# A four-layer graph network on one core: additions of features placed between the widened tiles, and both weight halves made inside the aggregation's blocks

## The diff under test

GpSimd adds one tile of `x_plus_h` behind each tile that it widens in the first aggregation, where it added up to four behind each block. The two pairs of weight halves swap places. ScalarE makes the high halves behind its sixth tile (j = 8) of the blocks k = 2 and k = 3, not behind their last one, and waits for 5 and 9 added tiles, not for all 10. VectorE makes both low halves at the end of its part of block k = 2, where it made one behind block k = 3's product with the degrees and the other after the loop.

```diff
-        w_pair = [[region(G + 5000 + 1024 * (2 * i + j), [KD, D], F16) for j in range(2)] for i in range(2)]
+        w_pair = [[region(G + 5000 + 1024 * (2 * (1 - i) + j), [KD, D], F16) for j in range(2)] for i in range(2)]
...
+            def x_plus_h(t):
+
+                pool.wait_ge(S["h_made"], t + 1)
+                pool.tensor_tensor(x_nm[0:ROWS, t, :], x_nm[0:ROWS, t, :], h32[0][t][0:ROWS, :], ALU.add).then_inc(S["x_plus_h"], 1)
+
             def widen(l, k):
 
-                for j in BY_POOL:
+                for i, j in enumerate(BY_POOL):
                     n = TILES * (l * KD + k) + j
                     if n == BY_POOL[1]:
                         pool.wait_ge(S["counts_turn_read"], 3 * TILES)
                     after(pool, "cT_used", n - QUAD + 1)
                     pool.tensor_copy(cntT_16[l][n % QUAD][0:ROWS, :], cntT[0:ROWS, j, :]).then_inc(S["cP_wide"], 1)
+                    if l == 0 and len(BY_POOL) * k + i < TILES:
+                        x_plus_h(len(BY_POOL) * k + i)
...
             for k in range(KD):
                 widen(0, k)
-                for t in range(4 * k, min(4 * k + 4, TILES)):
-                    pool.wait_ge(S["h_made"], t + 1)
-                    pool.tensor_tensor(x_nm[0:ROWS, t, :], x_nm[0:ROWS, t, :], h32[0][t][0:ROWS, :], ALU.add).then_inc(S["x_plus_h"], 1)
...
                         if l == 0 and k >= 1 and j == BY_ACT[3]:
                             agg_upper(k - 1)
+                        if l == 0 and k >= 2 and j == BY_ACT[5]:
+                            if k == 2:
+                                act.wait_ge(S["fit_set"], 1)
+                            act.wait_ge(S["x_plus_h"], (HEAD_HALF, TILES - 1)[k - 2])
+                            weights_first(3 - k)
...
-                    if l == 0 and k >= 2:
-                        if k == 2:
-                            act.wait_ge(S["fit_set"], 1)
-                            act.wait_ge(S["x_plus_h"], TILES)
-                        weights_first(3 - k)
...
             act.wait_ge(S["vec_in"], 16 * 10)
+            act.wait_ge(S["x_plus_h"], TILES)
...
-                if k == KD - 1:
-                    weights_rest(1)
                 dve.wait_ge(S["agg_hi"], k + 1)
                 tt(agg_pair[1][:, k, :], agg_one, agg_pair[0][:, k, :], ALU.subtract).then_inc(S["agg_read"], 1)
-            weights_rest(0)
+                if k == 2:
+                    weights_rest(1)
+                    weights_rest(0)
```

## The program it belongs to

```python
h = jnp.maximum(_layernorm(x, axis=-1), 0.0)
x = x + _L0_gnn_ref(h, edge_index, ...)

def _L0_gnn_ref(x, edge_index, W_l, b_l, W_r, gamma, beta):
    src, dst = (edge_index[0], edge_index[1])
    agg = jax.ops.segment_sum(x[src], dst, num_segments=n)
    cnt = jax.ops.segment_sum(jnp.ones((src.shape[0],), x.dtype), dst, num_segments=n)
    mean_agg = agg / jnp.maximum(cnt, 1.0)[:, None]
    h = mean_agg @ W_l.T + b_l + x @ W_r.T
    mu = jnp.mean(h, axis=0)
    var = jnp.var(h, axis=0)
    h = (h - mu) * jax.lax.rsqrt(var + EPS) * gamma + beta
    return jax.nn.relu(h) + x
```

## Where the time went without the edit

| What | Value |
|---|---|
| Median of 3 runs (lowest to highest) | 1220.95 us (1219.74 to 1223.14) |
| The profiled execution, its own time | 1218.21 us |
| Its span in the trace | 1216.4 us |
| TensorE (PE) matmuls busy | 1112.1 us, 91% |
| VectorE (DVE) busy | 921.4 us, 76% |
| ScalarE (ACT) busy | 719.2 us, 59% |
| GpSimd (POOL) busy | 75.1 us, 6% |
| PE busy from 161 to 181 us, with the granted clock | 15.96 of 20 us, 0.83 |
| PE busy from 194 to 209 us, with the granted clock | 11.10 of 15 us, 1.00 |
| PE busy from 209 to 230 us, with the granted clock | 21.00 of 21 us, 0.92 |

### Profiler output for the unedited kernel

The page is one execution under the profiler, slowest core; times in us unless marked ns, Lnnn a source line. Parts: engine busy times, 40 slices in busy tenths (PEclk is TensorE's granted clock), DMA queues, the critical chain, the costliest instruction groups (busy, mean ns, idle before and its releaser), DMA issues. The chain is left out here.

```text
span 1216.4 us, 16535 instructions
## 1 busy us (share of the span) xinstructions
PE 1112.1 (91%) x6096; PEld 702.9 (58%) x6096; DVE 921.4 (76%) x1675; ACT 719.2 (59%) x903; POOL 75.1 (6%) x126
## 2 busy tenths in 40 slices
PE   6999988978989958889999999969999999999996
PEld 4666644547765543344445444446557777777775
DVE  6999946137558795879988898955458888888885
ACT  3324756035557654168788777744147777777774
POOL 3000152000013000010000000000000000000000
PEclk9999989988999978979999999989989999999999
DMA  4000000030030002003111100000111101111002
GB/s 159 5 1 1 0 2 1 1 128 11 1 96 2 1 0 75 36 4 145 45 46 46 46 24 4 0 1 1 26 29 28 27 1 27 28 27 27 1 1 85
DMA packets 24772, 36.20 MB, mean 30 GB/s; under 512 B 11874, under 2 KB 13204, under 8 KB 24694
## 3 DMA queue, kind: packets, MB, share of 16 engines
q1 hardware_dynamic: 24694, 35.14, 9.6%
HBM read 26.03 MB, written 2.70 MB: 24 GB/s over the span
## 5 line engine op out<-in xcount | busy, mean ns | idle before, releaser
L63 PE MATMUL wide<-arena 128*128 128x512 f16 (+10 forms) x2172 | 445.8, 355 | 21.7 <-DVE arena L989 6.0
L63 PEld LDWEIGHTS wide<-arena 128*128 128x128 f16 (+5 forms) x2172 | 243.4, 121 | 196.0 <-issue 52.9
L1858 PE MATMUL wide<-arena 125*65 125x512 f32 (+1 forms) x480 | 180.8, 513 | 0.0
L1443 PE MATMUL wide<-ident,arena 125*125 125x125 f32 (+3 forms) x954 | 132.8, 287 | 11.8 <-ACT arena L638 4.7
L786 ACT ACTIVATE arena<-arena,b 125x1250 f32<-125x1250 f32 x80 | 106.7, 1336 | 57.7 <-PE wide L1858 53.4
L1336 DVE TENSOR_TENSOR arena<-wide,arena 125x1250 f32<-125x1250 f32 x80 | 116.7, 1459 | 28.4 <-PE wide L1848 28.3
L1443 PEld LDWEIGHTS wide<-ident,arena 125*125 125x125 f32 (+3 forms) x954 | 117.2, 188 | 22.4 <-issue 9.2
L869 ACT ACTIVATE arena<-wide 125x1000 f16<-125x1000 f32 x80 | 80.8, 1010 | 81.5 <-PE wide L1443 81.5
L1402 DVE SCALAR_TENSOR_TENSOR arena<-wide,arena 125x1000 f16<-125x1000 f32 x80 | 95.9, 1199 | 34.1 <-ACT arena L869 34.1
L1858 PEld LDWEIGHTS wide<-arena 125*65 125x65 f32 x480 | 62.9, 137 | 100.5 <-issue 94.1
L884 ACT ACTIVATE arena<-arena,neg_max,unit 125x1250 f32<-125x1250 f32 x80 | 114.3, 1429 | 5.7 <-DVE neg_max L1429 5.7
(11 more groups left out here) (271 smaller groups left out, 1264.7 us busy)
## 6 DMA issues: line engine op xcount, KB each, us to landing
arena<-rows_kept SPq DMA_DIRECT2D x16, 625.0 KB, 5.8
arena<-arena SPq DMA_DIRECT2D x40, 156.2 KB, 2.9
arena<-in_L_gnn_W SPq DMA_DIRECT2D x3, 1024.0 KB, 8.9
x_nm<-in_x SPq DMA_DIRECT2D x2, 1250.0 KB
out<-x_nm SPq DMA_DIRECT2D x1, 2187.5 KB
arena<-in_L_gnn_W_l SPq DMA_DIRECT2D x1, 1024.0 KB, 5.6
arena<-in_L_gnn_W_r SPq DMA_DIRECT2D x1, 1024.0 KB, 7.9
arena<-in_L_gnn_Wk SPq DMA_DIRECT2D x1, 1024.0 KB, 5.2
```

Source lines behind the costliest of these rows:

```text
L63: mm = pe.matmul(ps[0:rows, lo:hi], lhsT, rhs[:, lo:hi], start=start, stop=stop, skip_group_check=True)
L1443: return pe.transpose(dst, src, ident[0:k, 0:k])
L1858: m = pe.matmul(psW[1][0:VA, lo:hi], v_gat[0:ROWS, t, h, :], ring[n % RINGS][0:ROWS, lo:hi], start=(t == 0), stop=(t == TILES - 1))
```

## A guess before measuring

TensorE was taken to bound the first aggregation, standing twice there. Minus 5.1 us before the product and plus 2.3 us at the first stand gave minus 2.8 us: 1218.2 us, range 1213.0 to 1221.5.

## Timing with the edit

Run time stayed within half a per cent, down by 0.28%.

| Kernel | Median | Lowest to highest | Runs |
|---|---|---|---|
| before | 1221.83 us | 1218.36 to 1223.96 us | 16 |
| with the change | 1217.97 us | 1216.14 to 1221.17 us | 16 |

The ratio is 0.9972, with a 95% interval of 0.9962 to 0.9981: 3.4 us faster (2.3 to 4.6 us of 1221.83; the two medians as they stand differ by 3.9). The two profiled executions hide this, with spans of 1216.4 and 1216.2 us: the profile of before is of an execution near the fast end of its runs. So the comparison is made in the stretch that the change touches.

What follows compares the result with a forecast made beforehand.

Steps and rivals of the forecast that it cites:

- The first term: End of first aggregation: low halves made under block k = 3, product starts at its close; minus 3.90, minus 1.7, plus 0.5: minus 5.1 us.
- the second: First aggregation's start: TensorE stands 6.3 us for tile 4 instead of 4.04, then runs as slowly as before; loses 2.3 us.
- the first stand would move and not vanish: TensorE's 4.04 us wait in block k = 1 moves to tile 4, as GpSimd's 7.37 us first-use pause falls between widenings.
- the case without that stand: If GpSimd's 7.37 us was no first use, first stand and its low clock vanish: about 1210 us; chance one in ten.
- The fear that the clock would stay low through all of block k = 0: Behind the longer stand, 36 matmuls at low clock lose 6.5 us instead of 2.2: plus 1.5 us, 1222.5 us; slower 0.09.

## Looking back

### Why the prediction was right, and where its sizes were off

The prediction was 2.8 us faster by two opposite terms: 5.1 us gained before the product, 2.3 us lost in the first block. Measured were 3.4 us (2.3 to 4.6). The first term held; the second was too large by every trace, while the times leave its size open. The forecast time of 1218.2 us stands beside 1217.97, and that nearness is in part luck: it was counted from 1220.95 us, a median of 3 runs, and 2.8 us less than the 1221.83 us of the comparison would be 1219.0.

**The main cause.** The change is faster because the product with the weights no longer waits for VectorE's low weight half. Before, TensorE stood 3.90 us there, and its clock then ran at the lower level for a while. With only the weight halves made earlier and the additions left as they were, the kernel took 1216.19 against 1220.79 us, a ratio of 0.9964 (0.9952 to 0.9976). The product started at the moment the last block closed, and its 288 matmuls took 51.30 instead of 52.94 us.

**The term for the product** was 3.90 us of standing and 1.7 us of clock less 0.5 us by which ScalarE would hold its last tile back: 5.1 us. The rows that show it are these, before and then with the change. The four blocks of 128 features, k = 0 to 3, each close with three small matmuls on `zero_bf`; here are the closes of k = 2 and k = 3 and ScalarE's first row of the product's result:

```profile
193.81 0.22 PE L1555 MATMUL wide<-zero_bf 1*128 1x2 bf16 x3
204.73 0.22 PE L1555 MATMUL wide<-zero_bf 1*128 1x2 bf16 x3
223.55 1.39 ACT L700 ACTIVATE arena<-wide,vec,fit 128x1250 f32<-128x1250 f32 x1 [15.82 <-PE wide L63]
```

```profile
194.02 0.22 PE L1560 MATMUL wide<-zero_bf 1*128 1x2 bf16 x3
205.42 0.22 PE L1560 MATMUL wide<-zero_bf 1*128 1x2 bf16 x3
218.66 1.39 ACT L705 ACTIVATE arena<-wide,vec,fit 128x1250 f32<-128x1250 f32 x1 [10.24 <-PE wide L63]
```

The time from the close of block k = 3 to ScalarE's row shrank from 18.82 us (204.73 to 223.55) to 13.24 us (205.42 to 218.66), by 5.58 us. Block k = 3, from the close of k = 2 to its own, took 10.92 us before (193.81 to 204.73) and 11.40 us after (194.02 to 205.42): 0.48 us longer. This term held within 0.1 us. By a second profile of the kernel before, from the close of k = 2 to the product's end, it is 4.9 us (67.78 us there, 62.86 with the change).

**That the first stand would move and not vanish** also held. GpSimd's first addition of `h` to `x` has some 7 us in front of it wherever it stands. The change put it between two widenings of block k = 0, and TensorE stood 5.63 us there, instead of 4.04 in block k = 1. With one small addition of 8 columns placed at 29 us, ahead of all this, the pause of 7.23 us moved there. TensorE no longer stood in block k = 0, and the kernel took 1211.08 us, 9.0 us less than before; the prediction had put about 1210 us on the case without that stand. In the trace, the time from GpSimd's first widening to the product's end shrank by 7.0 us against the change (111.93 to 104.96). So the change left more in that pause than it gained.

What the new order of the additions brings once the pause is gone, no run shows, as the old order was not run with the early addition. An estimate from the rows of the kernel before: without the 7.37 us in front of its first addition, GpSimd would have come to the tile that TensorE waited for in block k = 1 at 157.4 us (164.72 less 7.37), a widening takes it 1.2 us, and TensorE wanted the tile at 161.95 (165.99 less 4.04). By that the old order would lose its stand too. Nor did the earlier weight halves need the new order: with the additions left behind each block the product did not wait either.

The Trainium skill, GPSIMD Engine Reference, section Instruction dispatch, says that the first call to a freshly loaded GpSimd kernel pays a load of about 6 us that shows as no instruction of its own. The traces agree in kind, with 6.75 to 7.37 us in front of the first addition; that it is code that is loaded no run here shows.

**The size that was off** is the loss in the first block, put at 2.3 us: a stand of 6.3 us in place of 4.04, with the matmuls behind it as slow as before. The traces show about half of that at most. The close of block k = 1, counted from GpSimd's first widening, came at 34.06 to 34.74 us in the four profiles with the additions behind each block, and at 35.29 and 35.30 us in the two that have them between the tiles and the pause still in front of them: 0.55 to 1.24 us later.

In the pair of profiles that gives 0.55 us (34.74 before, 35.29 with the change), 1.75 us are missing. Of these, 0.6 is the pause itself (6.75 us where 7.37 was taken over), and 0.5 is the lower clock behind the stand (12 matmuls in 3.83 us, where the old stand's 4.35 was taken over). The remaining 0.6 was left out of the sum: behind the old stand, eight small transposing matmuls and the 12 matmuls after them ran slowly too, and this ended with the old stand:

```profile
170.13 1.05 PE L1548 MATMUL small<-ident_bf,arena 125*128 125x125 bf16 x8
170.98 2.47 PE L63 MATMUL wide<-arena 125*128 125x512 f16 x12
```

At full clock these take 0.60 and 2.29 us. Part of this split belongs to the execution, as the second profile of the kernel before shows: there the old stand was 3.61 us, the 12 matmuls behind it took 3.84 us and the eight small ones 0.77.

In time the loss is less clear. With only the additions moved, and the weight halves made as before, the kernel was 3.0 us slower (1.7 to 4.5), but by the second profile of before the moved additions cost 1.4 us from the first widening to the product's end (117.06 against 115.64); what makes the rest of the 3.0 us is open. The whole change against the weight halves alone loses 1.0 us in time (a gain of 3.4 against one of 4.4) and 0.9 us in that stretch (111.93 against 111.04). And 4.4 gained and 3.0 lost, each measured by itself, make 1.4 us, not 3.4, though the ends of their intervals (-1.6 to 4.2) reach past it. So the runs settle the sign of this term and not its size.

The fear that the clock would stay low through all of block k = 0 behind the longer stand did not come true: the block's last 24 matmuls in a row, behind the small ones for the node degrees, took 4.44 us, as before.

### What to carry to other kernels

Before moving an operation on GpSimd, see whether it is the first of its sort, and what stands in front of it with no releaser: such a pause travels with the operation, and it is best paid by a tiny call while the engine is idle (here 7.23 us at 29 us, in some 115 us of idle time). A stand of TensorE can be worth more than its length, as the matmuls behind it may run at the lower clock: here 3.90 us and another 1.6 us (52.94 less 51.30). So a half-microsecond hold inside a running block is a good price for removing one. Two profiled executions can differ by more than a small gain: compare the stretch that was changed, and take a second profile of the kernel before when the rest does not add up.

### What the runs showed of the hardware that was not expected

- Not each operation pays on its first use. In the kernel before, GpSimd's first select had 8.18 us in front of it and its first all-reduce 7.15 us, but its first scalar operation on a tile, at 532.63 us, came 0.3 us after the start of the operation before it, which took 0.21 us. Which operations come in together the runs do not show. Once paid, it was not paid again: GpSimd's next all-reduce, at 307.16 us, came 0.14 us after the VectorE work that it waited for had ended, and in the change casts and additions alternate with no such pause.
- The first widening on GpSimd took 3.15 us with the change and 3.08 us with the early addition, where most later ones took 1.22 us: the early addition does not pay for this. What does is open.
- TensorE's clock can go either way behind one and the same stand. After 3.36 or 3.37 us of standing at the start of the second aggregation, 60 matmuls took 10.81 us at a granted clock of 1.00 in one execution of the kernel before, and 12.48 us at 0.86 in another; the profiles of the five other kernels have 12.48 us too.
